# Reordered ScalarE and VectorE programs in a three-layer network on one core

**Profiler page.** How to read it: one execution, slowest core, us unless ns; L and a number is a source line. 1 busy time by engine, 2 the same in 40 slices (tenths; PEclk the granted TensorE clock), 3 DMA queues, 4 the chain that set the end, 5 groups by cost and what they waited for, 6 DMA issues and landing times.

```text
span 253.8 us, 2896 instructions
## 1 busy us (share of the span) xinstructions
PE 233.0 (92%) x1022; PEld 183.5 (72%) x1022; DVE 195.6 (77%) x250; ACT 153.5 (60%) x239; POOL 8.3 (3%) x16
## 2 busy tenths in 40 slices
PE   5987997997997988989999999999999999999982
PEld 1765875875865866868677888888888888888662
DVE  1689599598699499985965878999887999619434
ACT  4869379379478577858476536464546677333620
POOL 1000000000000000000000031000000000000023
PEclk9999999999999999999999999999999999999985
DMA  5999747656666567665482543787666425220000
GB/s 182 414 407 393 256 145 275 217 176 240 205 206 216 209 203 233 192 224 171 159 262 87 181 149 111 256 316 269 209 211 223 154 79 165 80 85 4 0 0 1
DMA packets 13550, 47.99 MB, mean 189 GB/s; under 512 B 1888, under 2 KB 2272, under 8 KB 11744
## 3 DMA queue, kind: packets, MB, share of 16 engines
q1 hardware_dynamic: 13248, 47.29, 54.4%
q10 hardware_dynamic: 288, 0.52, 0.7%
HBM read 47.80 MB, written 0.00 MB: 188 GB/s over the span
## 4 chain that ended last, share of the span: by engine, by line
PE 52%; DVE 18%; ACT 18%; issue 5%; DMA 4%; SPq 1%; POOL 1%; POOLq 0%; ACTq 0%; DVEq 0%
PE acc L766 48%; DVE xt_lo L524 7%; ACT xt_hi L443 4%; DMA xs_raw<-x 4%; ACT xr_hi L443 3%; ACT unused L399 3%; DVE x_sum L575 3%; ACT xe_hi L443 2%; PE acc L897 2%; DVE xe_lo L524 2%; ACT we_hi L405 1%; DVE x_sum L580 1%; ACT stage L405 1%; PE acc L885 1%; ACT x_sum L453 1%
## 5 line engine op out<-in xcount | busy, mean ns | idle before, releaser
L443 ACT CAST xe_hi<-xe_raw 128x1024 fp32r<-128x1024 f32 (+1 forms) x49 | 50.5, 1031 | 47.8 <-PE acc L766 44.0
L524 DVE TENSOR_TENSOR xe_lo<-xe_raw,xe_hi 128x1024 fp32r<-128x1024 f32 (+1 forms) x49 | 58.8, 1199 | 26.0 <-ACT xe_hi L443 25.9
L766 PE MATMUL acc<-xe_lo,we_hi 128*128 128x512 f32 x176 | 69.0, 392 | 1.1 <-DVE xe_lo L524 1.1
L766 PE MATMUL acc<-xe_hi,we_lo 128*128 128x512 f32 x176 | 68.6, 390 | 0.0
L766 PE MATMUL acc<-xe_hi,we_hi 128*128 128x512 f32 x176 | 48.3, 391 | 0.3 <-PE acc L766 0.3
L766 PEld LDWEIGHTS acc<-xe_lo,we_hi 128*128 128x128 f32 x176 | 33.0, 188 | 9.8 <-issue 3.1
L766 PEld LDWEIGHTS acc<-xe_hi,we_hi 128*128 128x128 f32 x176 | 32.9, 188 | 7.4 <-issue 0.7
L766 PEld LDWEIGHTS acc<-xe_hi,we_lo 128*128 128x128 f32 x176 | 33.0, 188 | 6.8
L524 DVE TENSOR_TENSOR xt_lo<-x_sum,xt_hi 128x2048 fp32r<-128x2048 f32 x14 | 32.1, 2290 | 7.3 <-ACT xt_hi L443 7.3
L443 ACT CAST xt_hi<-x_sum 128x2048 fp32r<-128x2048 f32 x14 | 26.6, 1903 | 8.9 <-DVE x_sum L585 5.2
L766 PE MATMUL acc<-xt_lo,ws_hi 128*128 128x512 f32 x56 | 22.3, 398 | 6.7 <-DVE xt_lo L524 6.7
(11 more groups left out here) (87 smaller groups left out, 269.3 us busy)
## 6 DMA issues: line engine op xcount, KB each, us to landing
xe_raw<-x SPq DMA_DIRECT2D x51, 512.0 KB, 3.9
xs_raw<-x SPq DMA_DIRECT2D x14, 1024.0 KB, 5.1
stage<-w SPq DMA_DIRECT2D x21, 256.0 KB, 4.7
xe_raw<-x ACTq DMA_DIRECT2D x2, 256.0 KB, 5.0
stage<-w SPq DMA_DIRECT2D x2, 128.0 KB, 4.2
w_raw<-w SPq DMA_DIRECT2D x1, 64.0 KB, 3.3
w_sb<-w SPq DMA_DIRECT2D x1, 8.0 KB, 3.1
w_sb<-w SPq DMA_DIRECT2D x1, 16.0 KB, 3.0
```

Source lines behind the costliest of these rows:

```text
L443: act.copy(hi_of(u, part), raw_of(u, part)).then_inc(hi_ready, 1)
L524: dve.tensor_tensor(lo_of(u, part), raw_of(u, part), hi_of(u, part).bitcast(F32), ALU.subtract)\
L766: return pe.matmul(acc[:, bank, :], w, x, start=first, stop=True, skip_group_check=True)
```

**Old kernel.**

| what | value |
|---|---|
| time, median of 3 runs (lowest to highest) | 254.1 us (253.92 to 254.76) |
| profiled execution: time, span | 255.57 us, 253.8 us |
| granted TensorE clock, mean | 0.984 |
| TensorE busy (matmuls) | 233.0 us, 92% of the span |
| VectorE busy | 195.6 us, 77% |
| ScalarE busy | 153.5 us, 60% |
| DMA | 47.99 MB, mean 189 GB/s |

**Computes.**

```python
def layer_norm(x):
    mu = jnp.mean(x, axis=-1, keepdims=True)
    sigma = jnp.sqrt(jnp.mean((x - mu) ** 2, axis=-1, keepdims=True))
    return (x - mu) / sigma

x1, x2 = (x[:, :F], x[:, F:])                       # F = 5120
h1 = leaky_relu(layer_norm(x1 @ W1.T))              # leaky_relu: max(0.05 x, x)
h2 = leaky_relu(layer_norm(x2 @ W1.T))
h1 = leaky_relu(layer_norm(h1 @ W2.T))
h2 = leaky_relu(layer_norm(h2 @ W2.T))
h = jnp.concatenate([h1, h2], axis=-1)
h = leaky_relu(layer_norm(h @ W3.T))
return h @ W4.T
```

**Patch.** The units are grouped into runs, each the eight-product units up to a seven-product unit (`es`), that unit (`n`), and the eight-product units behind it (`after`). ScalarE and VectorE go through a list written for each run instead of unit by unit: the sums and splits of `n` stand between those of the `es` ahead of it. The one count of `hi_ready`, `lo_ready` and `used` becomes one semaphore per buffer (`R`, `T`, `E0`, `E1`), and `Part` numbers the parts of its own buffer. The SyncE list issues loads in the order in which the new lists release the raw buffers; the first half of x goes from ScalarE's queue to SyncE's, between the two halves of the first weights. Each half of an eight-product pair of x lies in DRAM as one block of 128 rows of 4 KB, where it was half of each 8 KB row. TensorE's program has the same matmuls in the same order; it waits for the counts of its buffers. The place of `centre_w23`, and of the loads of w2, w3 and w4, moves.

```diff
-def following(u):
-    return UNITS[u.n + 1] if u.n + 1 < len(UNITS) else None
+def runs():
+    starts = [0] + [u.n + 1 for u in SEVENS]
+    ends = [u.n for u in SEVENS] + [len(UNITS)]
+    es = [UNITS[a:b] for a, b in zip(starts, ends)]
+    return list(zip(es, SEVENS + [None], es[1:] + [[]]))
+RUNS = runs()
+def crosses(run):
+    return run[0].g != run[-1].g
...
-        hi_ready = sem("hi_ready")
-        lo_ready = sem("lo_ready")
-        used = sem("used")
+        hi_ready = {buffer: sem("hi_ready_" + buffer) for buffer in x_hi}
+        lo_ready = {buffer: sem("lo_ready_" + buffer) for buffer in x_hi}
+        used = {buffer: sem("used_" + buffer) for buffer in x_hi}
...
                 if nth >= S_RING:
-                    sp.wait_ge(lo_ready, SEVENS[nth - S_RING].parts[0].n + 1)
-                sp.dma_start(xs_raw[:, s, :], x[u.g, u.pair]).then_inc(xs_landed[s], 16)
+                    sp.wait_ge(lo_ready["R"], SEVENS[nth - S_RING].parts[0].nth)
+                sp.dma_start(xs_raw[:, s, :], x[u.g, u.pair].rearrange("(p n) -> p n", p=P)).then_inc(xs_landed[s], 16)
             def load_half(half):
                 if half not in HALVES:
                     return
                 part = HALVES[half]
                 s, landed = e_slot(half)
-                block0 = 2 * part.c
                 if half >= E_RING:
-                    sp.wait_ge(lo_ready, HALVES[half - E_RING].n + 1)
-                sp.dma_start(xe_raw[:, s, :], x[part.g, part.pair, :, block0 * NC:(block0 + 2) * NC])\
-                    .then_inc(xe_landed[s], 16)
+                    sp.wait_ge(lo_ready[HALVES[half - E_RING].buffer], HALVES[half - E_RING].nth)
+                sp.dma_start(xe_raw[:, s, :], x_half_of(part.g, part.pair, part.c)).then_inc(xe_landed[s], 16)
+            def load_halves(u, k):
+                load_half(u.parts[k].half + E_RING)
+            def load_w_after(u):
+                if u.g == 0 and u.n + W_RING < len(FIRST):
+                    load_w(u.n + W_RING)
             pair = UNITS[0].pair
+            first_half = x_half_of(0, pair, 0)
             sp.dma_start(w_raw[:, 0, 0:N1], w1[pair, :, 0:N1]).then_inc(first_w_landed, 16)
+            sp.dma_start(xe_raw[:, 0, 0:NC], first_half[:, 0:NC]).then_inc(first_x_landed, 16)
             sp.dma_start(w_raw[:, 0, N1:], w1[pair, :, N1:]).then_inc(w_landed[0], 16)
+            sp.dma_start(xe_raw[:, 0, NC:], first_half[:, NC:]).then_inc(xe_landed[0], 16)
             load_half(1)
             load_w(1)
             load_half(2)
+            load_w(2)
             load_half(3)
-            load_w(2)
             load_seven(0)
-            for u in UNITS:
-                if u.kind == "S":
-                    load_seven(u.nth + S_RING)
-                else:
-                    load_half(u.parts[-2].half + E_RING)
-                if u.n == 0:
-                    load_w(W_RING)
-                    load_seven(1)
-                if u.n + 1 + W_RING < len(FIRST):
-                    load_w(u.n + 1 + W_RING)
-                if u.kind != "S":
-                    load_half(u.parts[-1].half + E_RING)
-                if u.n == 4:
+            load_w_after(UNITS[0])
+            load_halves(UNITS[0], 1)
+            load_halves(UNITS[0], 2)
+            load_seven(1)
+            load_w_after(UNITS[1])
+            for es, n, after in RUNS:
+                if n:
+                    load_w_after(n)
+                for j, u in enumerate(es[1:], 1):
+                    if j > 1:
+                        load_w_after(u)
+                    for k in range(len(u.parts)):
+                        load_halves(u, k)
+                        if n and j == 1 and k == 0 and not crosses(es):
+                            load_seven(n.nth + S_RING)
+                if n and (len(es) == 1 or crosses(es)):
+                    load_seven(n.nth + S_RING)
+                for j, u in enumerate(after[:2]):
+                    load_w_after(u)
+                    if j == 0:
+                        for k in range(len(u.parts)):
+                            load_halves(u, k)
+                if es[0].n == W23_UNIT:
...
-                    act.wait_ge(used, part.before)
-                act.copy(hi_of(u, part), raw_of(u, part)).then_inc(hi_ready, 1)
+                    act.wait_ge(used[part.buffer], part.before)
+                act.copy(hi_of(u, part), raw_of(u, part)).then_inc(hi_ready[part.buffer], 1)
...
-            act.dma_start(xe_raw[:, 0, 0:NC], x[0, u.pair, :, 0:NC]).then_inc(first_x_landed, 16)
-            act.dma_start(xe_raw[:, 0, NC:], x[0, u.pair, :, NC:2 * NC]).then_inc(xe_landed[0], 16)
...
-            for u in UNITS[1:]:
-                nxt = following(u)
-                prepare_w = nxt and nxt.n in W_AT
-                hi(u, u.parts[0])
-                if u.n == len(FIRST) - 2:
-                    copy_p1(0)
-                if prepare_w:
-                    start_w(nxt)
-                hi(u, u.parts[1])
-                if prepare_w:
-                    end_w(nxt)
-                if u.kind == "F":
+            for i, (es, n, after) in enumerate(RUNS):
+                if not n:
+                    copy_p1(GROUPS - 1)
+                    for part in es[1].parts:
+                        hi(es[1], part)
+                    break
+                if crosses(es):
+                    copy_p1(es[0].g)
+                    start_w(es[2])
+                    for k in range(2):
+                        for u in es[1:3]:
+                            hi(u, u.parts[k])
+                    for part in es[3].parts:
+                        hi(es[3], part)
+                    layer1_end(es[0].g)
+                    for part in es[4].parts:
+                        hi(es[4], part)
                     for b in range(B):
-                        for m in range(M):
-                            leak1(u.g - 1, b, m)
-                        for m in range(M):
-                            square1(u.g - 1, b, m)
-                if u.n == len(FIRST) + 1:
-                    for b in range(B):
-                        layer2_end(0, b)
-                if u.kind == "D":
-                    copy_p1(u.g)
-                    hi(u, u.parts[2])
-                    hi(u, u.parts[3])
+                        layer2_end(es[0].g, b)
+                    hi(n, n.parts[0])
+                    hi(n, n.parts[1])
+                else:
+                    if i:
+                        hi(n, n.parts[0])
+                    for j, u in enumerate(es[1:], 1):
+                        if j > 1:
+                            start_w(u)
+                        hi(u, u.parts[0])
+                        if i == 0:
+                            start_w(n)
+                        elif j == 1:
+                            end_w(n)
+                            hi(n, n.parts[1])
+                        hi(u, u.parts[1])
+                    if i == 0:
+                        hi(n, n.parts[0])
+                    if i == 0 or len(es) == 1:
+                        end_w(n)
+                        hi(n, n.parts[1])
+                start_w(after[0])
+                hi(after[0], after[0].parts[0])
+                if len(after) > 1:
+                    start_w(after[1])
+                hi(after[0], after[0].parts[1])
+                start_w(RUNS[i + 1][1])
...
-                dve.wait_ge(hi_ready, part.n + 1)
+                dve.wait_ge(hi_ready[part.buffer], part.nth)
                 dve.tensor_tensor(lo_of(u, part), raw_of(u, part), hi_of(u, part).bitcast(F32), ALU.subtract)\
-                    .then_inc(lo_ready, 1)
+                    .then_inc(lo_ready[part.buffer], 1)
...
+            def sums(u):
+                new_w = u.n in W_AT
+                if new_w:
+                    w_two_sums(u)
+                two_sums(u)
+                if new_w:
+                    w_third_sum(u)
+                third_sum(u)
+                if new_w:
+                    w_fourth_sum(u)
+                fourth_sum(u)
...
-            for u in UNITS[1:]:
-                nxt = following(u)
-                prepare_w = nxt and nxt.n in W_AT
-                g = u.g
-                if u.kind == "S":
-                    lo(u, u.parts[0])
-                    if prepare_w:
-                        w_lo(nxt)
-                    lo(u, u.parts[1])
-                elif u.kind == "D":
-                    for part in u.parts:
-                        lo(u, part)
+            for i, (es, n, after) in enumerate(RUNS):
+                g = es[0].g
+                if not n:
                     for k in range(4):
                         seven_into(g, k)
-                elif u.n == len(FIRST) - 2:
-                    lo(u, u.parts[0])
-                    w_lo(nxt)
+                    for part in es[1].parts:
+                        lo(es[1], part)
+                    break
+                if crosses(es):
                     seven_into(g, 0)
```

(135 more changed lines are left out.)

**Forecast.** TensorE, once fed, sets the end at 0.227 us per product; only the first group's 14.2 us lost to starving can return. With about 2 us of waits remaining, 254.1 - 12 = 242 us, range 238.6 to 248.5.

**Effect.** Faster: a run takes 5.2% less time than it did.

The changed kernel takes 241.55 us (240.22 to 242.13, 4 runs) against 254.43 us (253.92 to 255.15): a ratio of 0.9484 (0.9435 to 0.9534), 12.9 us less. The profiled execution is 241.95 us, its span 240.2 us (253.8 before).

A forecast was written before the change was run, and what follows sets the result against it.

The forecast's parts named there:

- the time that TensorE lost: First group of x rows, 25.18 to 130.46 us: 401 products, 91.1 us at 0.227 each, took 105.28; 14.2 us lost.
- TensorE's pace sets the end, and only the first group can win: Whole kernel: TensorE, once fed, runs without gaps; only starved stretches shrink, so nothing can be won in the second group (150 to 225).
- 12 of the 14.2 lost us come back: First group of x rows: 14.2 us lost, about 2 us expected to remain as small waits; 254.1 - 12 = 242 us.
- VectorE comes late rather than short of time: First group: VectorE has 85.16 us of work in 105.28; the lists put casts, sums and differences directly ahead of use.
- The gain comes from making the pieces xr and xt during the eight-product pairs, which the shared count had tied down: First group's sets: sums, xr and xt pieces made during two eight-product pairs, freed from one shared count; most of 14.2 us returns.
- three waits, each in front of a late piece: Each first-group set: TensorE waits 0.28 us before low products of xe, 0.50 before xr, 1.12 before xt, released by VectorE.
- Start and tail move by a few tenths: Start and tail of the kernel: little movement; first loads queue on one engine, a few tenths either way.
- The rival, new lists that block the second group: Second group: 1.5 us in-order wait in each of eight seven-product pairs costs 12 us, time about 257; slower 0.08.

**Why the prediction was right, and where its reason was not.**

The prediction was 242 us in a range of 238.6 to 248.5; 241.55 was measured. The number came from the time that TensorE lost, which was read rightly, and not from which moves win it back; that second part was wrong in the main, and the sum did not depend on it.

**The main cause.** In the first group the kernel before ran in a closed loop through the lists of three engines: TensorE frees a buffer of xe, ScalarE casts xe and prepares weights, VectorE makes the sums, ScalarE casts xr and xt with other weights in between, VectorE makes the low part of xt, TensorE goes on. Its 18.4 us were the period of a set whose 69 products need 15.7 us. The change makes the weight work and the sums earlier, in time in which both engines waited (in the first group of the kernel before, ScalarE 19.3 us for TensorE ahead of casts of xe, and VectorE 14.0 us for these casts), and the loop becomes shorter than the products. Moving only these in the kernel before, with its shared counts, loads and order of x, took it from 254.70 to 244.15 us, and four periods of the loop from 73.5 to 63.6 us (the changed kernel: 63.0), two of them at the 15.64 us of the products. With the old loads and layout of x put back, the changed kernel took 242.67 us against 254.95 of the kernel before; with the old lists put back and all else changed, 253.89.

**TensorE's pace sets the end, and only the first group can win: right.** The same products took 105.28 us before and 92.87 after; at the pace of the full stretches they would take 91.1. The second group was full before and after.

**12 of the 14.2 lost us come back: right in size.** 12.4 came back there, and 1.8 stayed. The prediction expected about 2 us to stay as small waits, because VectorE would be 93% busy. It is 90% busy (83.89 of 92.87 us), and the waits of over 0.2 us recorded in the stretch are two: 0.83 us near the end of the group, where VectorE collects the seven-product sums ahead of a low part of xe, and 0.30 us at its very end, where TensorE waits for itself. The other 0.6 us are in no recorded wait. That the size came out near 2 us is in part luck.

**VectorE comes late rather than short of time: right.** Its busy time did not change (195.6 us both times).

**The gain comes from making the pieces xr and xt during the eight-product pairs, which the shared count had tied down: wrong in the main.** This was the step that failed. With the changed kernel's casts and low parts of xr and xt put back behind those of the eight-product pair, in the four sets of two such pairs behind the first, it took 241.49 us; in the traces these sets took 0.9 us more, of the 10.5 that the change wins in them. The prediction saw three waits, each in front of a late piece, and took the pieces themselves to be late in their lists. Of the sums it said the same, and there it was right. The chain of waits, followed through one whole set, would have shown that other work stood in the loop: 1.61 us of the next unit's weights between the casts of xr and xt, 1.6 us of the pair's own weights behind the cast of xe, and the sums behind that. Taking away only the first of them brought 7.3 us. Separate counts let pieces be ordered freely, and TensorE uses the parts in the order of its own program whatever the counts; that counts cost or win time by themselves no run shows.

**Start and tail move by a few tenths: too small.** They gave 0.83 and 0.36 us. The first product started at 5.28 us, not 6.26. ScalarE began on the first weights at 2.96 us instead of 4.56: before, two loads of x had been issued from ScalarE's queue beside them. In the five traces with the old first loads this start lay between 3.81 and 4.59 us, in the three with the new ones between 2.92 and 2.96; which difference between these loads does it was not tested. With the old lists kept and all else changed, the kernel took 253.89 us against 254.95: 1.06 us for loads, layout and counts.

**The rival, new lists that block the second group: did not happen.** TensorE is busy for all of a stretch of 75 us there.

The Trainium skill, Perfetto Trace Analysis, section "Optimization Strategy", says that the same gap repeating on the engine that should be saturated can mean that there is no room for the next tile (the number of buffers, the size of the tiles). Here the gaps repeated, and nearly all of them went with the same buffers, when weight work and sums were moved in two lists (254.70 to 244.15 us); so more buffers were not needed. What more buffers would do no run shows.

**What to carry to other kernels.**

When a gap repeats with a fixed period while no engine is full, follow the chain of waits through a whole period back to its own start: if it closes on itself, its length is the period, and each item in it that does not need what the loop carries can go to where its engine waits. Look in the lists first for work that belongs to another item (here the next weights between two casts) and for work placed behind a wait that it doesn't share. Do the moves one at a time: here the first was worth most (7.3 us), and the next only handed the loop to another engine's list.

**What the runs showed of the hardware that was not expected.**

In the profiled execution of the changed kernel the granted TensorE clock was 0.72 between 18 and 24 us, after waits of 0.91 and 1.34 us for the first seven-product pair, and the products that followed started 0.43 us apart (the lower level, 1.2 GHz) instead of 0.23 (2.4 GHz). With the pieces put back, the same stretch had waits of 1.06 and 1.32 us and a clock of 1.00. Windows from 18 to 24 us, the changed kernel, then that one:

```profile
18.00:24.00 6.00, 4.55 (x12) 3.35 (x13) 6.00 (x6) 6.00 (x16) 0.00 (x0) 0.72 1.01 405
```

```profile
18.00:24.00 6.00, 4.46 (x18) 3.34 (x19) 6.00 (x6) 6.00 (x15) 0.00 (x0) 1.00 1.03 408
```

The first low product of xt came at 24.35 us in the one and at 22.91 in the other: 1.4 us between two executions with nearly the same waits. In a third, with the old loads and layout put back, waits of 1.21 and 1.34 us were followed by a clock of 0.70 between 20 and 25 us. The runs do not show what decides between the two. The Trainium skill, TensorE: Matmul & The Clock Gate, Part 1, gives 426.7 ns from start to start for 512 columns at the lower clock; the rows agree (21.43, 21.86 and 22.29 us).
